# Per-token attention with q, k and v of a tile in rows of (part, dimension, head), and the weighted sums of values in PSUM

## The diff under test

The columns of the projection are put in the order part (q, k, v), dimension, head; the transposed weight is permuted once, when it is copied out of PSUM. So k and v of one dimension lie in 16 neighbouring elements, where they were 24 elements apart. `num` moves from its own SBUF buffer to columns 256 to 383 of the PSUM bank of the other tile's scores, and TensorE waits for `o_ready` of tile s-2 before it writes the scores of tile s.

```diff
-        qkv = sb("qkv", [P, 4, H1, 3, D1])
+        qkv = sb("qkv", [P, 4, 3, D1, H1])
...
-        nmax, den, num = sb("nmax", [P, 2, H1]), sb("den", [P, 2, H1]), sb("num", [P, H1, D1])
+        nmax, den = sb("nmax", [P, 2, H1]), sb("den", [P, 2, H1])
...
         def q_of(t):
-            return qkv[:, t % 4, :, 0, :].rearrange("p h d -> p d h")
+            return qkv[:, t % 4, 0, :, :]
 
         def k_of(t):
-            return qkv[:, t % 4, :, 1, :].rearrange("p g d -> p d g")
+            return qkv[:, t % 4, 1, :, :]
 
         def v_of(t):
-            return qkv[:, t % 4, :, 2, :].rearrange("p g d -> p d g")
+            return qkv[:, t % 4, 2, :, :]
 
         def ps_part(t, part):
-            return qkv_ps[:, t % 3, 0:QKV].rearrange("p (h c d) -> p h c d", h=H1, c=3)[:, :, part, :].rearrange("p h d -> p d h")
+            return qkv_ps[:, t % 3, part * P:(part + 1) * P].rearrange("p (d h) -> p d h", h=H1)
+
+        def num(t):
+
+            return score_ps[:, (t + 1) % 2, H1 * H1:H1 * H1 + P].rearrange("p (h d) -> p h d", h=H1)
...
-                nc.scalar.activation(wT[:], score_ps[:, 0, 0:QKV], ACT.Copy).then_inc(wT_ready, 1)
+                nc.scalar.activation(wT[:].rearrange("p (c d h) -> p c d h", c=3, d=D1),
+                                     score_ps[:, 0, 0:QKV].rearrange("p (h c d) -> p c d h", h=H1, c=3), ACT.Copy).then_inc(wT_ready, 1)
...
-                            nc.scalar.activation(qkv[:, t % 4, :, :, :].rearrange("p h c d -> p (h c d)"), qkv_ps[:, t % 3, 0:QKV],
+                            nc.scalar.activation(qkv[:, t % 4, :, :, :].rearrange("p c d h -> p (c d h)"), qkv_ps[:, t % 3, 0:QKV],
...
-                    nc.vector.tensor_reduce(num[:], pv_prod[:, t % 2, :, :, :], AX.X, ALU.add).then_inc(num_ready, 1)
+                    nc.vector.tensor_reduce(num(t), pv_prod[:, t % 2, :, :, :], AX.X, ALU.add).then_inc(num_ready, 1)
...
-                    nc.vector.tensor_tensor(o_tok[:, t // TPG % 2, t % TPG, :].rearrange("p (h d) -> p h d", h=H1), num[:],
+                    nc.vector.tensor_tensor(o_tok[:, t // TPG % 2, t % TPG, :].rearrange("p (h d) -> p h d", h=H1), num(t),
                                             den[:, t % 2, :, None].broadcast_to([P, H1, D1]), ALU.mult).then_inc(o_ready, 1)
...
                             pe.wait_ge(centred, s - 1)
+                        if s >= 3:
+                            pe.wait_ge(o_ready, s - 2)
```

## The program it belongs to

```python
def _L0_attn_ref(x, Wqkv, Wproj, bproj):          # x (2, 1024, 128)
    qkv = jnp.einsum('bnm,fm->bnf', x, Wqkv)      # 384 values a token
    qkv = qkv.reshape(b, n, N_HEADS, -1)          # 16 heads x (q, k, v) x 8
    q, k, v = (qkv[..., :dh], qkv[..., dh:2 * dh], qkv[..., 2 * dh:])
    scores = jnp.einsum('bnhd,bngd->bnhg', q, k) / SCALE
    attn = jax.nn.softmax(scores, axis=-1)        # over the 16 heads g
    out = jnp.einsum('bnhg,bngd->bnhd', attn, v)
    return jnp.einsum('bni,mi->bnm', out.reshape(b, n, -1), Wproj) + bproj

x = x + _layernorm(_L0_attn_ref(_layernorm(x), ...))
x = x + _layernorm(_L0_ffn_ref(_layernorm(x), ...))   # six layers
```

## Baseline

| what | us |
|---|---|
| median of three runs | 1913.44 |
| the profiled execution, its own time | 1918.62 |
| its span | 1916.8 |
| stage of the first attention: starts of the first and last `num` reduction (L354) | 40.8 and 173.6 |
| 50 to 100 us: busy VectorE / GpSimd / TensorE / ScalarE | 49.42 / 38.58 / 34.37 / 9.62 |
| granted TensorE clock, 50 to 100 / 100 to 150 / 150 to 200 / 200 to 250 us | 0.93 / 0.86 / 0.67 / 0.78 |
| shortest, median, longest `o_tok` multiply (L359) | 0.291 / 1.582 / 2.591 |
| GpSimd in the layers, 1024 elements: L667 (two full operands) / L673 (one of them broadcast) | 2.364 / 1.937 each |

### Its profile

How to read it: one execution, slowest core, us unless ns; L and a number is a source line. 1 busy time by engine, 2 the same in 40 slices (tenths; PEclk the granted TensorE clock), 3 DMA queues, 4 the chain that set the end, 5 groups by cost and what they waited for, 6 DMA issues and landing times. The chain is left out here.

```text
span 1916.8 us, 66310 instructions
## 1 busy us (share of the span) xinstructions
PE 1732.7 (90%) x29548; PEld 1053.4 (55%) x29548; DVE 1481.3 (77%) x1486; ACT 1031.4 (54%) x1357; POOL 1161.3 (61%) x578
## 2 busy tenths in 40 slices
PE   5776699999999999998999999999998999999996
PEld 3443365555555555555556555555555655555552
DVE  3995598888788787887888878878788788787742
ACT  2222465565565565556556546556555655655653
POOL 4784687565567565566656657656665665655631
PEclk8987699999999999999999999999999999999998
DMA  4000021121222112221113212112211111221110
GB/s 142 1 0 1 17 69 52 36 60 43 79 69 53 45 52 75 57 63 51 41 46 89 60 49 61 43 49 86 63 48 50 52 47 40 63 62 46 51 42 22
DMA packets 75888, 99.48 MB, mean 52 GB/s; under 512 B 22486, under 2 KB 35540, under 8 KB 75476
## 3 DMA queue, kind: packets, MB, share of 16 engines
q1 hardware_dynamic: 74916, 94.91, 18.2%
q10 hardware_dynamic: 688, 0.33, 0.1%
HBM read 18.64 MB, written 1.05 MB: 10 GB/s over the span
## 5 line engine op out<-in xcount | busy, mean ns | idle before, releaser
L667 POOL TENSOR_TENSOR rot<-rot 128x1024 f32<-128x1024 f32 x192 | 452.4, 2364 | 384.0 <-DVE rot L822 383.9
L673 POOL TENSOR_TENSOR rot<-rot,rsqrt 128x1024 f32<-128x1024 f32 x192 | 368.0, 1937 | 222.6 <-ACT rsqrt L718 222.6
L934 PE MATMUL ring<-w_qkv,xsA 128*128 128x512 f32 x768 | 371.0, 606 | 6.9 <-PEq L150 4.5
L819 DVE TENSOR_TENSOR rot<-ring,rope_layer 128x1024 f32<-128x1024 f32 x192 | 234.3, 1220 | 95.5 <-ACT squares L709 82.9
L709 ACT ACTIVATE squares<-ring 128x1024 f32<-128x1024 f32 x192 | 195.8, 1020 | 178.1 <-PE ring L934 177.7
L948 PE MATMUL ring<-ident,rot 128*128 128x128 f32 x1536 | 207.5, 278 | 36.8 <-DVE l_prob L842 25.0
L948 PEld LDWEIGHTS ring<-ident,rot 128*128 128x128 f32 x1536 | 173.7, 142 | 110.9 <-issue 62.6
L822 DVE TENSOR_TENSOR rot<-ring,rope_layer 128x1024 f32<-128x1024 f32 x192 | 232.9, 1213 | 0.0
L703 ACT ACTIVATE oT_grp<-ring 128x1024 f32<-128x1024 f32 x96 | 98.4, 1025 | 239.2 <-PE ring L985 175.3
L830 DVE TENSOR_REDUCE ss<-squares 128x16 f32<-128x1024 f32 x192 | 220.3, 1189 | 0.2 <-issue 0.2
L978 PE MATMUL ring<-pT,v_win 64*64 64x32 f32 x9216 | 203.5, 221 | 16.8 <-issue 16.8
(11 more groups left out here) (122 smaller groups left out, 2595.9 us busy)
## 6 DMA issues: line engine op xcount, KB each, us to landing
v_win<-v_tok SPq DMA_DIRECT2D x384, 128.0 KB, 2.4
v_win<-v_tok SPq DMA_DIRECT2D x384, 64.0 KB, 2.1
w_qkv<-in_L_ffn_Wqkv SPq DMA_DIRECT2D x18, 512.0 KB, 5.9
w_o<-in_L_ffn_Wo SPq DMA_DIRECT2D x24, 128.0 KB
w<-in_L_ffn_W SPq DMA_DIRECT2D x6, 341.0 KB
xin<-in_L_attn_x SPq DMA_DIRECT2D x4, 256.0 KB, 4.6
rope<-in_rope SPq DMA_DIRECT2D x1, 1024.0 KB, 7.3
out<-e_rows SPq DMA_DIRECT2D x4, 256.0 KB, 2.3
```

Source lines behind the costliest of these rows:

```text
L667: nc.gpsimd.tensor_tensor(rot[:, x, n % 2, :], rot[:, x, n % 2, :], rot2[:, x, :], ALU.add).then_inc(rot_ready[x], 1)
L673: nc.gpsimd.tensor_tensor(hv, hv, yv[:, x * HEADS:(x + 1) * HEADS, None].broadcast_to([P, HEADS, DH]), ALU.mult).then_inc(unit_ready[x], 1)
L819: nc.vector.tensor_tensor(heads(rot[:, x, n % 2, :]), heads(unit(kind, n)), table(0), ALU.mult).then_inc(t1_ready[x], 1)
L934: m = nc.tensor.matmul(ps[:, h * GT:(h + 1) * GT], c.xsA[:, tile_col(n):tile_col(n) + P], wt.qkv[:, layer % 2, f:f + GT], start=True, stop ...
```

## Measured

Faster: a run takes 1.3% less time than it did.

The kernel with the change takes 1888.81 us (median; 1885.75 to 1889.62), against 1913.3 us for the kernel before (1903.45 to 1919.16). The ratio is 0.987, with a 95% interval of 0.984 to 0.990: 24.5 us less.

A forecast was written before the change was run, and what follows sets the result against it. VectorE was taken to pace the first stage, falling from 8.85 to 6.4 us a tile, with GpSimd at 6.1; a tile every 7.0 us saves 16 x 1.85 = 30 us. 1913.4 - 29 = 1884 us, 8 in 10 between 1868 and 1899.

The forecast's parts named there:

- normalising multiply: First-stage VectorE multiply of 128 elements, 1474 ns in the mean; with sums in PSUM near 0.3 us, saving 1.2 us a tile.
- an unchanged reduction: In the first stage's tiles, the reduction was to keep its 2.28 us.
- VectorE sets the pace: First-stage attention: VectorE, 49.42 of 50 us busy, paces one tile every 8.85 us; its work falls to 6.4 us.
- GpSimd was put second, as a floor: First stage: GpSimd's 7.35 us a tile caps the saving at 24 us; faster products give 6.1 us and 30 us saved.
- The tile was forecast at 7.0 us: First stage: a tile every 7.0 us in place of 8.85, saving 16 x 1.85 = 30 us.
- The wait on the shared operands: First stage: the multiply, both operands in SBUF, ends right behind GpSimd's p-v product; with sums in PSUM it should not wait.
- TensorE's new wait for the output: First stage: costs nothing, since VectorE does that work ahead of the q-k product that TensorE awaits anyway.
- The lower clock that the forecast feared at the start of the layers: Shifted stage draws a lower TensorE clock there, already 0.67 to 0.78, ending at 1925 us; slower by over 1%: 0.03.

## Afterwards

### Why the prediction was right in its sum and wrong in its cause

The stage is the first attention, which ends where the layers start (211.6 us before, 187.9 us after).

**The main cause of the measured 24.5 us is GpSimd's faster reading of k and v.** Its q-k product fell from 3085 to 2157 ns and its p-v product from 3136 to 2619 ns. With the sums in PSUM and only VectorE's k strided as before, the layers started at 190.1 us; with k and v strided for GpSimd as well they started at 203.3 us, and with GpSimd's alone strided at 204.1 us, against 189.0 us with neither. So GpSimd's part is 13 to 15 us of the stage's 23.7 us. (To let one engine alone read the old order, ScalarE wrote a second copy of q, k and v in it; the copy itself cost 1.1 us, 189.0 against 187.9.) From the scores of the tenth tile to those of the twelfth it took, with the sums in PSUM, 16.4 us whenever GpSimd read the old order and 14.9 to 15.0 us whenever it read the new one, whichever of the two VectorE read. Putting the sums of values into PSUM alone brought the layers forward by 8.3 us (211.6 to 203.3 us) in traces of one execution each, of which that of the sums was the fastest of ten, and the median by 4.8 us; on top of the new order it gave 4.1 us (192.0 to 187.9 us). VectorE's own faster q-k product gave about 1 us in the traces (190.1 against 189.0 us, both with the second copy). The medians of these two kernels are 11.7 us apart (1893.6 against 1882.0 us), and no trace shows where the rest of that lies, so VectorE's part is small in every trace but not bounded by the medians.

**The operations were sized rightly.** The forecast was 1.08 us for VectorE's q-k product, about 0.3 us for the normalising multiply, an unchanged reduction, and 2.2 to 2.7 us for each product of GpSimd. Measured were 1.054, 0.291, 2.284 (2.276 before), 2.157 and 2.619 us.

**The step that failed is "VectorE sets the pace".** It rested on VectorE being busy for 49.42 of 50 us, and it priced VectorE's q-k product at 1.25 us a tile, some 20 us. With GpSimd reading the old order, that product at 1054 ns gave 1909.4 us where 2335 ns gave 1908.0 us. A full VectorE was true, but beside it stood a round of waits through four engines: scores, mean matmul, centring, square, variance, logarithm and exponential, the softmax exponential behind them on ScalarE, GpSimd's p-v and q-k products, and the scores of the tile after next. Two tiles of it took 17.2 us before the change, from the scores of the tenth tile to those of the twelfth, and 14.9 us after: 1.5 us of the difference lie in GpSimd's part, 0.7 us in the scores, and none in the 4.88 us from the mean matmul to the softmax exponential, beside which VectorE's q-k product runs. VectorE's own work was on the round only in some steps. In the kernel before, one mean matmul ended at 98.5 us and its centring began at 99.95 us, because VectorE was still at the work that follows a normalising multiply of 1.58 us; with the sums in PSUM that multiply takes 0.29 us. Time taken off VectorE outside this round turned into a wait: VectorE's idle time ahead of the layer-norm centring rose from 14.2 us (13.2 + 1.0) to 43.0 us.

**GpSimd was put second, as a floor.** The forecast let its speed raise the saving from at most 24 to 30 us, because it was idle for 40.3 us ahead of its p-v product. It was idle for as long after the change (40.4 us): it waits for the softmax exponential, and then both its products delay the scores. Idle time ahead of an operation does not take the operation off the chain. Its two products lost 1.445 us together, 23 us over 16 tiles; the chain holds one pair of them for every two tiles, which makes 11.6 us, and 13 to 15 us came through. What can lie behind the rest is that TensorE's 16 groups of scores were shorter too: 68.3 us in sum with GpSimd reading the old order, 65.3 and 63.4 us in the two kernels with the second copy in which it read the new one.

**The tile was forecast at 7.0 us and took 7.65 us**, for the wait behind the mean matmul. The forecast put 6.4 us on VectorE and 6.1 us on GpSimd and named nothing for the 0.6 us above them. With that matmul ahead of the scores in TensorE's order a tile took 6.67 us and the kernel 1871.9 us. That the sum came out near all the same (1884 forecast, 1888.8 measured) was in part luck. The new order sped up both engines in one edit, so a saving booked on VectorE could arrive through GpSimd; and the forecast counted 16 shorter tiles and nothing else, while 5.6 us were gained before the first output and the tiles gave 18.1 us in place of 30.

**The wait on the shared operands was read rightly.** The multiply with both operands in SBUF took 291 to 2591 ns beside GpSimd's product, and with one operand in PSUM 291 or 292 ns in all 16 tiles. The Trainium skill, "SBUF — State Buffer", section "Who interferes with whom", says that a VectorE instruction with two SBUF inputs contends with a GpSimd instruction that reads SBUF and that one with at most one SBUF input, outside the two-port modes, doesn't; the two ranges agree with it. With the new order but the sums in SBUF the median was still 1556 ns.

**TensorE's new wait for the output was free, as forecast**: no idle time of TensorE ends on the `o_tok` multiply. **The lower clock that the forecast feared at the start of the layers did not come**: the last 31.6 us ahead of the layers had 0.50 of full speed, the 1.2 GHz level, in both kernels, and over the first 40 us of the layers the mean granted clock was 0.87 before and 0.91 after.

### What to carry to other kernels

An engine that is busy all the time sets the pace only if its work is also what the chain waits for; follow one score or one tile through all engines until it comes back, and price a change by what of it lies on that round. An engine with much idle time can carry the chain: here GpSimd waited 40 us of the stage, and its faster products were worth 13 to 15 us in the traces against about 1 us for that of the full VectorE. An edit that speeds up two engines at once can't show which of them counted; give each its own run. Side work put in order behind a long operation (the mean matmul behind the scores) makes every engine that needs it wait for that operation too.

### What the runs showed of the hardware

A step of 24 elements (96 bytes) in SBUF cost VectorE a factor of 2.2 for a 128x896 product (2335 against 1054 ns), while the same step in PSUM cost it nothing: the p-v product read v from PSUM with it in 1076 ns and without it took 1080 ns. The Trainium skill, "SBUF — State Buffer", section "Door 1: The DMA port swizzle", says that accesses to SBUF which each cross to a new 16-byte line pay a penalty; the first pair agrees.

For GpSimd the same step cost 43% in the product whose other operand is a broadcast (3085 against 2157 ns) and 20% in the one with two full operands (3136 against 2619 ns). The Trainium skill, "GPSIMD Engine Reference", section "7. Performance pitfalls for Q7 kernels", puts reads with a step of over 8 bytes at about 50% more; the first pair comes near it, the second does not.

The length of a group of score matmuls depends on what TensorE did before. With GpSimd reading the old order, after 4.51 us without work it took 5.41 us at a mean granted clock of 0.69 (73.3 to 78.8 us), between the levels of 1.2 and 2.4 GHz; the next group, after an idle stretch too short to show, took 3.62 us at 1.00, the 2.4 GHz level. The rows of that timeline:

```profile
73.34 5.41 PE L451 MATMUL score_ps<-qk_prod,ident 128*128 128x256 f32 x16 [4.51 <-POOL qk_prod L197]
...
81.48 3.62 PE L451 MATMUL score_ps<-qk_prod,ident 128*128 128x256 f32 x16
```

So a wait for GpSimd can cost TensorE another 1.8 us in the work behind it. The length of the last wait doesn't decide it alone: with the second copy written and GpSimd reading the new order, two groups of scores each came after 3.05 us of waiting, and one took 5.41 us and the other 3.72 us. Over the stage the 16 groups took 3.0 to 4.9 us less with GpSimd reading the new order (65.3 and 63.4 against 68.3 us, all with the sums in PSUM), which bounds what of the 13 to 15 us can have come this way in these traces.
